# Graph network on one core: register reads at the head of an attention step, and last edges of the max pass marked tile by tile

**Profiler page.** One profiled execution on the slowest core, in us unless ns is written; L12 is line 12 of the kernel. 1 busy time (PEld: TensorE's weight loads), 2 busy tenths in 40 slices (PEclk: granted clock), 3 DMA queues, 4 the chain that ended last, 5 costly groups with the idle time before them and its releaser, 6 DMA issues. The chain is left out here.

```text
span 11266.8 us, 144031 instructions
## 1 busy us (share of the span) xinstructions
PE 7316.1 (65%) x28197; PEld 5419.6 (48%) x28198; DVE 5870.1 (52%) x14191; ACT 1851.1 (16%) x4308; POOL 7956.5 (71%) x8330
## 2 busy tenths in 40 slices
PE   5777777774666666656666666566666656666665
PEld 3666666663444444445555555344444434444443
DVE  6666666666444444456666666333333333444444
ACT  1222222223333333311111111000000000000000
POOL 3666666662777777767777776777777767777776
PEclk8777777775555555567777777555555555555555
DMA  5444444443333333323333333222222222222222
GB/s 178 121 122 122 122 123 123 122 122 111 88 93 92 92 92 92 93 73 88 89 89 88 89 88 80 54 63 63 63 63 63 63 56 62 66 67 66 66 66 64
DMA packets 850712, 995.94 MB, mean 88 GB/s; under 512 B 371212, under 2 KB 609590, under 8 KB 850376
## 3 DMA queue, kind: packets, MB, share of 16 engines
q0 software_dynamic: 292864, 654.84, 21.8%
q1 hardware_dynamic: 490872, 305.98, 9.8%
q10 hardware_dynamic: 66640, 32.13, 1.0%
HBM read 899.80 MB, written 59.78 MB: 85 GB/s over the span
## 5 line engine op out<-in xcount | busy, mean ns | idle before, releaser
L405 POOL DMA_INDIRECT c_rows<-rows,idx x3328 | 3146.0, 945 | 1098.0 <-issue 952.9
L1155 PE MATMUL bank<-c_onehot,c_rows 128*128 128x128 f32 x6656 | 2610.3, 496 | 1484.6 <-DMA c_rows<-rows,idx 1330.1
L1117 DVE TENSOR_TENSOR acc<-acc,bank 128x128 f32 x4992 | 1439.8, 288 | 3518.5 <-PE bank L1155 3012.9
L1155 PEld LDWEIGHTS bank<-c_onehot,c_rows 128*128 128x128 f32 x6656 | 1663.5, 311 | 2438.4 <-DMA c_rows<-rows,idx 1880.3
L405 POOL DMA_INDIRECT kv<-kv_rows,idx x1664 | 1573.9, 946 | 977.8 <-issue 532.0
L405 POOL DMA_INDIRECT w_rows<-rows,idx x1664 | 1571.0, 944 | 674.4 <-issue 505.1
L405 POOL DMA_INDIRECT m_rows<-rows,idx x1664 | 1653.6, 994 | 533.9 <-issue 480.8
L1155 PE MATMUL bank<-w_onehot,w_scaled 128*128 128x128 f32 x3328 | 1290.6, 499 | 787.2 <-ACT w_scaled L1131 740.2
L1155 PEld LDWEIGHTS bank<-w_onehot,w_scaled 128*128 128x128 f32 x3328 | 830.4, 311 | 1252.0 <-ACT w_scaled L1131 1199.9
L1248 PE MATMUL bank<-ident,m_rows 128*128 128x128 f32 x1664 | 472.5, 329 | 740.0 <-DMA m_rows<-rows,idx 736.2
L1131 ACT ACTIVATE w_scaled<-w_rows,w_weight 128x128 f32<-128x128 f32 x1664 | 666.5, 401 | 1377.3 <-DMA w_rows<-rows,idx 981.0
(11 more groups left out here) (208 smaller groups left out, 6659.0 us busy)
## 6 DMA issues: line engine op xcount, KB each, us to landing
rel_wide<-rel_flat SPq DMA_DIRECT2D x208, 256.0 KB
w_a<-in_attr SPq DMA_DIRECT2D x208, 256.0 KB
m_resets<-start_pos SPq DMA_DIRECT2D x208, 256.0 KB
c_rows<-rows,idx POOLq DMA_INDIRECT x3328, 2.5
kv<-kv_rows,idx POOLq DMA_INDIRECT x1664, 2.8
w_rows<-rows,idx POOLq DMA_INDIRECT x1664, 2.5
m_rows<-rows,idx POOLq DMA_INDIRECT x1664, 2.5
idx<-in_src_tiles SPq DMA_DIRECT2D x1040, 4.0 KB
```

Source lines behind the costliest of these rows:

```text
L405: pool.indirect_dma_start(ring[:, slot, :], None, table, bass.IndirectOffsetOnAxis(ap=mem.idx[:, slot:slot + 1], axis=0)).then_inc(mem.gat ...
L1117: nc.vector.tensor_tensor(window, window, mem.bank[bank][:, k % 4 * P:(k % 4 + 1) * P], ALU.add).then_inc(added, 1)
L1155: nc.tensor.matmul(mem.bank[bank][:, k % 4 * P:(k % 4 + 1) * P], source, onehot[:, m % 2, k, :], start=True, stop=True).then_inc(sums_read ...
```

**Timings so far.**

| what | value |
|---|---|
| median of three runs | 11283.78 us |
| profiled execution: time, span | 11268.63 us, 11266.8 us |
| TensorE busy | 7316.1 us (65%) |
| VectorE busy | 5870.1 us (52%) |
| ScalarE busy | 1851.1 us (16%) |
| GpSimd busy | 7956.5 us (71%) |
| granted TensorE clock, mean | 0.622 of full speed |
| gathers: attention, weighted sum, max pass, two convolutions | 1664, 1664, 1664, 3328 |

**Computes.**

```python
x = _layernorm(x + attention(x, src, dst))          # below
x = _layernorm(x + weighted_sum(x, edge_attr_8, edge_attr_64, src, dst))
x = _layernorm(x + max_diff(x, src, dst))           # below
x = _layernorm(x + gcn(x, edge_index))              # two convolutions

# attention
score = jnp.einsum('edh,edh->eh', q[rows], k[cols])
m = jax.ops.segment_max(score, rows, num_segments=N)
p = jnp.exp(score - m[rows])
denom = jax.ops.segment_sum(p, rows, num_segments=N)
out = jax.ops.segment_sum((p / denom[rows])[:, None, :] * v[cols], rows, num_segments=N)

# max_diff
diff = x[dst] - x[src]
max_diff = jax.ops.segment_max(diff, dst, num_segments=x.shape[0])
out = jax.nn.relu(jnp.concatenate([x, max_diff], axis=1) @ W + b)
```

**Change tried.** In the attention, VectorE and TensorE read their registers (`tight`, `base`) at the head of a step instead of where they are used, and VectorE's wait for the second local scan (`max_ready`) moves from just behind the scan to just ahead of `edge_max`, which reads the scan. In the max pass, `lasts` is marked by eight `tensor_scalar` operations of one tile each, which compare `iota` with a column of `ends_now`, a float32 copy of eight columns of `rel_end`, in place of one `tensor_tensor` over all eight tiles. A small copy and a semaphore (`ends_copied`) come with it.

```diff
@@ attention, VectorE
             def batch(s, i, m, on):
                 c, mc, par = s - 3, (m - 3) % 4, (m - 3) % 2
+                if on(5):
+                    a = s - 5
+                    tight = load_flag(nc, mem.tight, mybir.EngineType.DVE, a)
+                    first = load_bases(nc, mem, mybir.EngineType.DVE, 8 * a, 1)[0]
                 if on(3):
 
                     dve.wait_ge(score_ps, c + 1)
...
                     nc.vector.tensor_tensor_scan(ps_max[:, ::-1], resets[:, par, 1, ::-1], ps_run[:, ::-1], -BIG,
                                                  ALU.add, ALU.max).then_inc(max_ready, 1)
-                    dve.wait_ge(max_ready, c + 1)
                 if on(5):
 
-                    a = s - 5
-                    tight = load_flag(nc, mem.tight, mybir.EngineType.DVE, a)
-                    first = load_bases(nc, mem, mybir.EngineType.DVE, 8 * a, 1)[0]
                     dve.wait_ge(alpha_ps, a + 1)
                     dve.sem_inc(add_steps, 1)
 
...
                 if on(3):
 
+                    dve.wait_ge(max_ready, c + 1)
                     nc.vector.tensor_tensor(edge_max[:, :, :], tile_of[:, :, :],
@@ attention, TensorE
             def batch(s, i, m, on):
                 c, mc, par = s - 3, (m - 3) % 4, (m - 3) % 2
+                if on(1):
+                    tight_q = load_flag(nc, mem.tight, mybir.EngineType.PE, s - 1)
+                if on(4):
+                    tight_b = load_flag(nc, mem.tight, mybir.EngineType.PE, s - 4)
                 if on(3):
...
                     q, q_par = s - 1, (m - 1) % 2
-                    tight_q = load_flag(nc, mem.tight, mybir.EngineType.PE, q)
...
                     b, b_par = s - 4, m % 2
-                    tight_b = load_flag(nc, mem.tight, mybir.EngineType.PE, b)
@@ max pass
-        lasts_ready, added, zeroed = sem("lasts_ready"), sem("added"), sem("zeroed")
+        lasts_ready, added, zeroed, ends_copied = sem("lasts_ready"), sem("added"), sem("zeroed"), sem("ends_copied")
+        ends_now = sb_in(nc, ctx, "ends_now", [P, 2, 8])
...
                                                      start, ALU.add, ALU.min).then_inc(minT_ready, 1)
+                    wait(dve, lasts_ready, s - 1)
+                    nc.vector.tensor_copy(ends_now[:, m % 2, :], mem.rel_end[:, bass.ds(8 * s, 8)]).then_inc(ends_copied, 1)
                 if on(1):
 
                     wait(dve, picked_ps, 2 * (s - 2))
-                    mark_targets(nc, mem.iota[:, :], mem.rel_end, lasts[:, (m - 1) % 2, :, :], s - 1).then_inc(lasts_ready, 1)
+                    dve.wait_ge(ends_copied, s)
+                    for k in range(8):
+                        last = nc.vector.tensor_scalar(lasts[:, (m - 1) % 2, k, :], mem.iota[:, :], ends_now[:, (m - 1) % 2, k:k + 1], None, ALU.is_equal)
+                    last.then_inc(lasts_ready, 1)
```

**Forecast.** The prediction took a loop through VectorE and TensorE to bound the attention above its gathers' floor, and GpSimd the max pass. 11284 us less 260 us from the attention, zero from the max pass, gave 11024 us, range 10920 to 11130.

**Outcome.** Change in run time: -3.7%.

The kernel took 10860.78 us (median of four runs, 10859.42 to 10861.47) against 11281.28 us before (median of four): a ratio of 0.9627, 95% interval 0.9611 to 0.9644, so about 420 us less. The profiled execution spans 10859.7 us, 407.1 us less than the one of before, which at 11268.63 us was some 13 us quicker than that median.

The account below looks back on a forecast made before the run.

Parts of the forecast that it names:

- the cut from 299.3 to 260 us: Attention: the gathers can give back at most their 299.3 us wait for line 583; uneven steps keep a part, leaving 260 us.
- The two terms of the sum: Attention step: 1.1 us gained on VectorE and 0.4 us on TensorE, 1.5 us a step, 312 us in 208 steps.
- I count zero: Max pass: eight small operations may free one gather a step (80 us gained) or block one or two longer; counted as zero.
- The rival that the operations would hold up two gathers a step: Max pass: 330 us lost, while the attention gives only 100 us: 11510 us; chance of slower 0.04.

**Why the prediction was wrong: the direction held, two sizes did not.**

The prediction forecast 11024 us, a gain of 260 us, all from the attention; the measured gain is 420 us (11281.28 to 10860.78 us). It named both mechanisms, but cut the first too far and counted the second as nothing. Either error alone would have left the time inside the range: 260 us and the 76 us of the max pass make 10948 us, and the 325 us of the attention alone 10959 us.

**Main cause, 325 of the 420 us: the loop through VectorE and TensorE became shorter than the gathers.** In the kernel before, a step of the attention took 11.6 us (2404.3 us from first to last gather, 208 steps) while its eight gathers need 8 x 1.25 = 10.0 us. GpSimd waited for line 583, VectorE's product with the probabilities. VectorE lost 1.28 us of each step between its second local scan and the addition of the window, where it read two registers, at 0.31 us each and some 0.05 us of preparation, waited for the scan and branched. After the change the addition follows the scan by 0.02 us in the step shown and by 0.13 us in the one before it, GpSimd's wait for the product is 9.4 us and not 299.3 us, and the stage takes 2078.8 us from first to last gather, 1.25 us each. With VectorE's two changes alone, TensorE and the max pass as before, the kernel gained 325 us (11268.30 to 10943.53 us), so they suffice. VectorE's reads alone gave 209 us, the moved wait alone 122 us; their sum, 331 us, is about what the two give together, and all the room there was.

**The step that failed in the attention: the cut from 299.3 to 260 us.** The prediction took GpSimd's wait for line 583, 299.3 us, as the most that could be gained, and left a part of it to uneven steps. The true room was larger and was used up: 34.8 us of further waiting stood under "issue" in the same line of the profile (532.0 us before, 497.2 us after), and 324.7 us went in all. The room could have been read before: the gathers' idle time under "issue" and for line 583 was 831.3 us, of which 1664 gaps of 0.30 us are 499 us, so 332 us were waiting. Uneven steps remain (one in four is about 12 us long), but they cost the gathers almost nothing: the wait for the product is down to 9.4 us, with a ring of gathered tiles between the two engines.

**The two terms of the sum were mis-sized as well, because TensorE's matmuls in the loop became shorter.** The prediction put 1.1 us a step on VectorE and 0.4 us on TensorE. VectorE's changes alone gave 1.56 us (325 us over 208 steps), and with them the loop was no longer what bounds the step, so it may have gained more: in steps of that run VectorE no longer waits 1.31 us ahead of the addition, waits 0.49 us less for TensorE ahead of `picked`, the operation that takes the result of TensorE's next product (1.42 to 0.93 us), and 0.17 us more ahead of the first scan (1.12 to 1.29 us). TensorE's reads alone gave 0.59 us a step (123 us) for 0.46 us less "issue" ahead of the 16 matmuls that spread the query rows. What the estimate lacked in both is the length of these matmuls. Before, TensorE stood idle for 2.35 and 0.86 us ahead of them, the granted clock fell to 0.50 (1.2 GHz), and they took 3.78 us; in a step after the change in which it stood for 1.13 and 0.35 us the clock stayed at 1.00 (2.4 GHz) and they took 2.05 us. Over the attention their mean was 415 ns before, 389 ns with TensorE's reads alone moved, 372 ns with VectorE's changes alone, 364 ns with all; the mean granted clock from 300 to 2200 us was 0.79, 0.81, 0.84 and 0.83. Other steps after the change took up to 3.78 us, so the clock did not stay up in all of them. The Trainium skill's page "TensorE: Matmul & The Clock Gate" (section "Part 1: The HAM clock gate") says that the array runs at 1.2 or 2.4 GHz by how busy it has lately been; these rows agree, with 0.50 and 1.00 of 2.4 GHz. Beside VectorE's changes TensorE's reads then add only some 15 to 20 us, within the uncertainty, since the gathers set the step (2093.7 us from first to last gather without TensorE's part, 2078.8 us with it).

**The step that failed in the max pass: "I count zero".** The prediction saw that one gather a step took 1.35 us beside the 1.20 us marking, put 80 us on it, and set this off against the chance that eight small operations might block more. With the max pass changed alone the kernel gained 76 us (11283.96 to 11207.85 us). GpSimd bounds that pass, and its idle time is the same before and after (533.9 us); what fell is the time of the gathers themselves, from 1653.6 to 1579.6 us. The rival that the operations would hold up two gathers a step is refuted: a gather that starts beside them takes a median of 0.95 us and at most 1.08 us (from 4570 to 6585 us), and the longest of the whole pass takes 1.14 us where it took 1.98 us.

**Why the gather is no longer held up.** The long marking read two tensors from SBUF. The profile of before shows that it held the gather until it had ended: of 208 markings, 206 have a gather that starts beside them, and each of these ends 0.80 to 0.83 us after the marking, whether it began 0.04 or 0.86 us into it. Two pairs:

```profile
6002.80 1.20 DVE L393 TENSOR_TENSOR lasts<-iota,rel_end 128x1024 f32<-128x1024 f32 x1
...
6003.38 1.44 POOL L405 DMA_INDIRECT m_rows<-rows,idx  x1 [0.30 <-issue]
...
6023.60 1.20 DVE L393 TENSOR_TENSOR lasts<-iota,rel_end 128x1024 f32<-128x1024 f32 x1
...
6024.26 1.37 POOL L405 DMA_INDIRECT m_rows<-rows,idx  x1 [0.30 <-issue]
```

The same profile had the control, too: in the convolutions the same marking reads `iota` from PSUM, is as long (1220 ns), and a gather that starts beside it takes 0.94 to 0.95 us (164 of them from 7100 to 9000 us). The Trainium skill's page "SBUF — State Buffer" (section "SBUF: two separate sides") says that VectorE and GpSimd share a pair of SBUF ports, locked for a whole instruction, and that a VectorE operation with two SBUF inputs holds off a GpSimd operation that reads SBUF. The rows above agree (the gather's indices, `idx`, lie in SBUF), and the runs say how much the length matters: with eight operations that still read two SBUF tensors, a gather beside them took a median of 1.04 us, ended mostly at steps of 0.2 us from the marking's end, the distance at which the short operations follow each other, and the kernel gained 64 of the 76 us. So most of the gain came from the cut into short operations, a smaller part from the second tensor's replacement by a column of scalars. That the ports are what is shared was not tried directly, and the max pass was not run with `iota` in PSUM.

**What to carry to other kernels.**

Where a gathering engine sets the floor of a pass, add up its gaps by their usual length: what exceeds that under "issue" is waiting too, and belongs to the room that a faster consumer can win. In this kernel two register reads of 0.31 us each, behind a wait that had drained the engine, cost 0.85 us a step there (the gap fell from 1.31 to 0.46 us when they alone moved to the head of the step); look first for reads that stand between such a wait and the next operation. And where a gather is longer than its kind, look at which VectorE operation it stands beside. If it ends a fixed time after that operation, whenever it began, cutting the operation into short ones can be enough, even if they take longer in sum (1.80 us against 1.20 us here).

**What the runs showed of the hardware that was not expected.**

- The eight `tensor_scalar` operations with a column of scalars take a median of 281 ns each and follow each other every 0.22 us (1.80 us for eight); the kernel's two operations of the same size with a constant, in the projection of the inputs, take 227 and 220 ns. With two SBUF tensors, eight `tensor_tensor` operations of that size took a median of 285 ns each and 1.68 us for eight, so the form with scalars was no quicker.
- Reads at the head of the step are not free everywhere. Every fourth step, which is where the loop of four unrolled steps begins anew, VectorE waits longer ahead of its first scan than before: 103.6 us in 37 waits from 600 to 2200 us, 2.8 us each, against 59.8 us in 32, 1.9 us each. It goes with VectorE's reads: 2.7 us each with these alone moved, 1.7 us with the wait alone moved. The rows of after show both the wait and that four steps nevertheless take 40 us, the time of 32 gathers:

```profile
1951.80 0.42 DVE L545 TENSOR_TENSOR_SCAN bank<-resets,bank 64x128 f32<-64x128 bf16 x1 [2.70 <-issue]
...
1991.93 0.42 DVE L545 TENSOR_TENSOR_SCAN bank<-resets,bank 64x128 f32<-64x128 bf16 x1 [3.22 <-issue]
```

In the kernel before, the same distance is 46.2 us:

```profile
1956.00 0.42 DVE L541 TENSOR_TENSOR_SCAN bank<-resets,bank 64x128 f32<-64x128 bf16 x1 [2.27 <-issue]
...
2002.20 0.42 DVE L541 TENSOR_TENSOR_SCAN bank<-resets,bank 64x128 f32<-64x128 bf16 x1 [1.81 <-issue]
```
